# The short chains of the layer norms on GpSimd instead of VectorE, in both layers of an attention and feed-forward kernel

### Which function is being tuned?

```python
x = x + attn0(layernorm(x), c)     # q + tril(c c^T) q, no softmax
x = x + moe(layernorm(x))          # 8 experts, the top 2 of each row, silu(h1) * h2, H = 512
x = x + attn1(layernorm(x), c, c, mask)   # softmax(q c^T / 16, masked rows) c
x = x + ffn(layernorm(x))          # rmsnorm, rounding to 8 bits, ternary weights,
                                   # gelu, H = 1024, twice such a linear layer
layernorm(x) = (x - mean(x)) / sqrt(var(x) + 1e-5)   # over the 256 numbers of a row
```

### What does the change do?

The chains of all batches but the first of each attention move from VectorE to GpSimd, written with the forms of instruction that GpSimd has (one of two tensors or one tensor with two constants), so a chain is 22 instructions instead of 17 (19 for the feed-forward norms, as many as before). GpSimd runs a chain of the first attention between the scatters, a whole chain at a time, each link waiting for the one before. The z of the first eight tiles is made two steps later, that of tiles 8 to 19 one step later, or none at 18 and 19. `scale_gaps` stays where it was. The chains of the feed-forward norm run on GpSimd between the centring of tiles; the last of these chains is run three links at a step.

```diff
+def rsqrt_small(pool, ch, y, w, u, g):
+    ch.link(pool.tensor_scalar(y.bitcast(I32), w.bitcast(I32), -0.5, float(RSQRT_SEED), ALU.mult, ALU.add))
     yield
-    chain.join()
-    chain.post(dve.tensor_scalar(y.bitcast(I32), y.bitcast(I32), -1, RSQRT_SEED, ALU.mult, ALU.add))
+    for more, by, plus in ((None, -0.5, 1.5), (-10.0 / 3.0, 0.375, 1.875)):
+        ch.link(pool.tensor_tensor(u, y, y, ALU.mult))
+        yield
+        ch.link(pool.tensor_tensor(u, u, w, ALU.mult))
+        yield
+        if more is not None:
+            ch.link(pool.tensor_scalar(g, u, more, None, ALU.add))
+            yield
+            ch.link(pool.tensor_tensor(u, u, g, ALU.mult))
+            yield
+        ch.link(pool.tensor_scalar(u, u, by, plus, ALU.mult, ALU.add))
+        yield
+        ch.link(pool.tensor_tensor(y, y, u, ALU.mult))
+        yield
+def variance(pool, ch, st, mean, gap, var, by, plus):
+    ch.post(pool.tensor_tensor(mean, st[:, :, 1], st[:, :, 4], ALU.add))
+    ch.post(pool.tensor_tensor(gap, st[:, :, 1], st[:, :, 4], ALU.subtract))
+    ch.link(pool.tensor_tensor(var, st[:, :, 2], st[:, :, 5], ALU.add))
     yield
-    for _ in range(3):
-        chain.join()
-        chain.post(dve.tensor_tensor(u, y, y, ALU.mult))
-        yield
-        chain.join()
-        chain.post(dve.scalar_tensor_tensor(out=u, in0=u, scalar=-0.5, in1=v, op0=ALU.mult, op1=ALU.mult))
-        yield
-        chain.join()
-        chain.post(dve.scalar_tensor_tensor(out=y, in0=u, scalar=1.5, in1=y, op0=ALU.add, op1=ALU.mult))
-        yield
-
-
+    ch.post(pool.tensor_scalar(mean, mean, 0.5, None, ALU.mult))
+    ch.post(pool.tensor_tensor(gap, gap, gap, ALU.mult))
+    ch.link(pool.tensor_scalar(var, var, by / D, plus, ALU.mult, ALU.add))
+    yield
+    ch.link(pool.tensor_scalar(gap, gap, 0.25 * by, None, ALU.mult))
+    yield
+    ch.link(pool.tensor_tensor(var, var, gap, ALU.add))
+    yield
+VARIANCE_N = 8
 RSQRT_N = 11
...
-        NORM = 17
+        NORM0, NORM = 17, VARIANCE_N + RSQRT_N + 3
+        LINKS = 17
...
-        z_step = {t: t + 7 if t < 8 else t + 9 for t in range(SOON)}
+        z_step = {t: t + 9 if t < 8 else t + 10 for t in range(17)}
+        z_step.update({17: 26, 18: 27, 19: 28})
...
+        def normed(b):
+            return NORM0 + NORM * b
...
+            def norms(b):
+                lo, hi = spans[b]
+                x0, x1, z0, z1 = batches[b]
+                pool.wait_ge(norms_made, normed(b - 1))
+                if x1 > x0:
+                    pool.wait_ge(x_stat, x1)
+                if z1:
+                    pool.wait_ge(x1_stat, z1)
+                ch = Chain(pool, norms_made, normed(b - 1))
+                m, gap, vr, r, u = (a[:, lo:hi] for a in (msum, mdif, var, rst, tmp))
+                for _ in variance(pool, ch, stt[:, lo:hi, :], m, gap, vr, 1.0, LN_EPS):
+                    pass
+                for _ in rsqrt_small(pool, ch, r, vr, u, gap):
+                    pass
+                ch.post(pool.tensor_scalar(m, m, -1.0, None, ALU.mult))
+                ch.link(pool.tensor_tensor(nsc[:, lo:hi], r, unit[:, lo:hi], ALU.mult))
+                ch.post(pool.tensor_tensor(nbi[:, lo:hi], m, nsc[:, lo:hi], ALU.mult))
+                assert ch.n == NORM, ch.n
...
-            for t in range(T):
+            pool.wait_ge(set_up, SET_UP)
+            for s0 in range(T + 1):
+                for b in batch_step:
+                    if batch_step[b] == s0:
+                        norms(b)
+                for t in z_tiles.get(s0 - 1, ()):
+                    scatter(t)
+            norms(len(batches) - 1)
+            for t in range(SOON, T):
...
-            def norms(b):
-                lo, hi = spans[b]
-                x0, x1, z0, z1 = batches[b]
-                if x1 > x0:
-                    dve.wait_ge(x_stat, x1)
-                if z1:
-                    dve.wait_ge(x1_stat, z1)
-                ch = Chain(dve, norms_made, NORM * b)
+            def first_norms():
+                lo, hi = spans[0]
+                dve.wait_ge(x_stat, batches[0][1])
+                ch = Chain(dve, norms_made, 0)
                 s_in = stt[:, lo:hi, :]
                 m, gap, vr, r, u = (a[:, lo:hi] for a in (msum, mdif, var, rst, tmp))
                 ch.post(v.tensor_tensor(m, s_in[:, :, 1], s_in[:, :, 4], ALU.add))
                 ch.post(v.tensor_tensor(gap, s_in[:, :, 1], s_in[:, :, 4], ALU.subtract))
                 ch.post(v.tensor_tensor(vr, s_in[:, :, 2], s_in[:, :, 5], ALU.add))
-                yield
...
-                norm_links = norms(b[0]) if b else iter(())
...
-            norm_links, choice_links = norms(len(batches) - 1), choose(LAST)
+            choice_links = choose(LAST)
...
-        LINKS = 16
+        LINKS0, LINKS = 16, VARIANCE_N + RSQRT_N + 3
+        NORM_N = VARIANCE_N + RSQRT_N
+        def normed(b):
+            return LINKS0 + LINKS * b
...
-                    pool.wait_ge(fnorms, 2 + NORM_N * [t0 <= t < t1 for t0, t1 in NORMED].index(True))
+                    pool.wait_ge(fnorms, 4 + NORM_N * [t0 <= t < t1 for t0, t1 in NORMED].index(True))
...
+                def norms(b):
+                    t0, t1 = NORMS[b]
+                    pool.wait_ge(norms_made, normed(b - 1))
+                    pool.wait_ge(x2_stat, t1)
+                    ch = Chain(pool, norms_made, normed(b - 1))
+                    n = t1 - t0
+                    vr, r, g = (a[:, 0:n] for a in (var, rst, gap))
+                    m, u = (small[:, k, 0:n] for k in range(2))
+                    for _ in variance(pool, ch, stt[:, t0:t1, :], m, g, vr, 1.0, LN_EPS):
+                        pass
+                    for _ in rsqrt_small(pool, ch, r, vr, u, g):
+                        pass
+                    ch.link(pool.tensor_scalar(qsc[:, t0:t1], r, -1.0 / 16.0, None, ALU.mult))
+                    ch.link(pool.tensor_tensor(u, m, qsc[:, t0:t1], ALU.mult))
+                    ch.post(pool.tensor_scalar(qbi[:, t0:t1], u, -1.0, None, ALU.mult))
+                    assert ch.n == LINKS, ch.n
+                def ffn_norms(n):
+                    t0, t1 = NORMED[n]
+                    cols = slice(t0, t1)
+                    pool.wait_ge(x3_stat, t1)
+                    ch = Chain(pool, fnorms, NORM_N * n)
+                    vr, y, u = (a[:, cols] for a in (fvar, frst, ftmp))
+                    yield from variance(pool, ch, st3[:, cols, :], fmean[:, cols], u, vr, 1.0 + RMS_EPS,
+                                        LN_EPS * RMS_EPS)
+                    yield from rsqrt_small(pool, ch, y, vr, u, fgap[:, cols])
+                    assert ch.n == NORM_N
+                for b in range(1, 5):
+                    norms(b)
+                advance(ffn_norms(0), NORM_N)
                 for t in range(R):
                     centre(t)
+                norms(5)
+                advance(ffn_norms(1), NORM_N)
+                advance(ffn_norms(2), NORM_N)
                 for t in range(3):
                     round_x(t)
                     centre(t + R)
+                last_norms = ffn_norms(3)
...
+                    advance(last_norms, 3)
...
-                def norms(b):
-                    part = slice(*NORMS[b])
+                def first_norms():
...
-                        advance(chain, 2)
-                        advance(f, 1)
...
-                CHAIN_AT = {s: b for b, s0 in enumerate((0, 4, 7, 12, 20)) for s in range(s0, s0 + 3)}
-                CHAIN_AT = {s: b + 1 for s, b in CHAIN_AT.items()}
-                FFN_AT = {s: n for n, s0 in enumerate((15, 23, 31)) for s in range(s0, s0 + 5)}
-                coming = [norms(b) for b in range(len(NORMS))]
...
-                def ffn_norms(t0, t1, before):
-                    cols = slice(t0, t1)
-                    ch = Chain(dve, fnorms, before)
-                    m, vr, y, u = (a[:, cols] for a in (fmean, fvar, frst, ftmp))
-                    dve.wait_ge(x3_stat, t1)
...
+                    dve.wait_ge(fnorms, NORM_N * (Q * b // R + 1))
...
-                    advance(normed[3], 2 if s < 12 else NORM_N)
```

More of the change, by code:

```diff
@@ L109, in advance @@
         next(sequence, None)
-def rsqrt_steps(dve, chain, y, v, u):
-    chain.join()
-    chain.post(dve.tensor_scalar(y.bitcast(I32), v.bitcast(I32), 1, None, ALU.logical_shift_right))
+def rsqrt_small(pool, ch, y, w, u, g):
+    ch.link(pool.tensor_scalar(y.bitcast(I32), w.bitcast(I32), -0.5, float(RSQRT_SEED), ALU.mult, ALU.add))
     yield
-    chain.join()
-    chain.post(dve.tensor_scalar(y.bitcast(I32), y.bitcast(I32), -1, RSQRT_SEED, ALU.mult, ALU.add))
-    yield
-    for _ in range(3):
-        chain.join()
-        chain.post(dve.tensor_tensor(u, y, y, ALU.mult))
-        yield
-        chain.join()
-        chain.post(dve.scalar_tensor_tensor(out=u, in0=u, scalar=-0.5, in1=v, op0=ALU.mult, op1=ALU.mult))
-        yield
-        chain.join()
-        chain.post(dve.scalar_tensor_tensor(out=y, in0=u, scalar=1.5, in1=y, op0=ALU.add, op1=ALU.mult))
```

(78 more changed lines are left out.)

28 lines of the change are left out of this document (1 added, 27 removed).

### What does the profiler show before the change?

How to read it: one execution, slowest core, us unless ns; L and a number is a source line. 1 busy time by engine, 2 the same in 40 slices (tenths; PEclk the granted TensorE clock), 3 DMA queues, 4 the chain that set the end, 5 groups by cost and what they waited for, 6 DMA issues and landing times.

```text
span 652.8 us, 17639 instructions
## 1 busy us (share of the span) xinstructions
PE 556.6 (85%) x5888; PEld 472.2 (72%) x5888; DVE 501.8 (77%) x1534; ACT 380.5 (58%) x690; POOL 287.7 (44%) x372
## 2 busy tenths in 40 slices
PE   5897786788987999999999999924788767999997
PEld 5775675687877888999999998923566534666665
DVE  5896769798788877667676666518998587999996
ACT  2475963356756554444444444414568937999995
POOL 1054454004503668888643333340020034887655
PEclk9856555699999999999999999976998978999999
DMA  8999651576662559888756554648983100011112
GB/s 304 395 378 385 248 157 58 128 183 145 188 142 67 141 77 99 97 100 101 91 67 69 72 66 68 111 78 281 323 291 113 51 1 1 22 38 41 50 42 74
DMA packets 103166, 87.23 MB, mean 134 GB/s; under 512 B 55075, under 2 KB 94883, under 8 KB 102054
## 3 DMA queue, kind: packets, MB, share of 16 engines
q1 hardware_dynamic: 89782, 68.27, 36.3%
q0 software_dynamic: 13296, 17.83, 17.4%
HBM read 44.35 MB, written 32.41 MB: 118 GB/s over the span
## 4 chain that ended last, share of the span: by engine, by line
PE 49%; DVE 17%; issue 8%; ACT 7%; DMA 3%; SPq 2%; DVEq 1%; another core or an unknown queue 0%; POOL 0%; ACTq 0%; POOLq 0%
PE banks L784 21%; PE banks L797 11%; PE banks L1865 4%; PE banks L1841 3%; PE banks L1844 2%; PE banks L1855 2%; ACT w_slots L617 2%; DVE w_slots L1008 2%; DMA expert_rows_in<-rows_of_tokens 1%; DVE hidden_T_low L1238 1%; DVE h_rounded L2129 1%; PE banks L1781 1%; DVE hidden_T L1232 1%; DVE ffn_amax L2102 1%; PE banks L1774 1%
## 5 line engine op out<-in xcount | busy, mean ns | idle before, releaser
L784 PE MATMUL banks<-z_turned,w_of_block 128*128 128x128 f16 x3408 | 205.4, 221 | 3.9 <-DVE w_of_block L1224 2.4
L784 PEld LDWEIGHTS banks<-z_turned,w_of_block 128*128 128x128 f16 x3408 | 199.3, 99 | 7.5 <-DVE w_of_block L1224 3.1
L585 POOL DMA_INDIRECT rows_of_tokens<-x_rows,row_tokens x71 | 120.3, 1694 | 83.9 <-ACT x_rows L664 59.4
L577 POOL DMA_INDIRECT z_rows<-z_parts,places_in_regions x64 | 73.1, 1142 | 152.4 <-DVE z_parts L1000 95.3
L1232 DVE SCALAR_TENSOR_TENSOR hidden_T<-banks,blk_scales,silu_T 128x512 f32<-128x512 f32 x71 | 53.2, 750 | 82.4 <-PE banks L784 64.6
L655 ACT ACTIVATE hidden_T_high<-hidden_T 128x512 f16<-128x512 f32 x71 | 44.8, 631 | 118.7 <-DVE hidden_T L1232 89.7
L797 PE MATMUL banks<-w_slots,hidden_T_high 128*128 x568 | 98.6, 274 | 15.4 <-DVE hidden_T_low L1238 15.3
L1224 DVE COPY w_of_block<-w_slots 128x4096 f16 x71 | 87.0, 1226 | 2.6 <-issue 1.3
L797 PE MATMUL banks<-w_slots,hidden_T_low 128*128 x284 | 77.8, 274 | 0.0
L797 PEld LDWEIGHTS banks<-w_slots,hidden_T_high 128*128 128x128 f16 x568 | 53.4, 98 | 27.1 <-issue 19.7
L648 ACT ACTIVATE silu_T<-banks,blk_scales 128x512 f32<-128x512 f32 x71 | 48.6, 684 | 33.1 <-PE banks L784 29.2
(11 more groups left out here) (286 smaller groups left out, 1111.4 us busy)
## 6 DMA issues: line engine op xcount, KB each, us to landing
w_of_block<-in_ctx_and_x_turned SPq DMA_DIRECT2D x16, 512.0 KB
w_slots<-in_w SPq DMA_DIRECT2D x8, 1024.0 KB, 8.6
x_rows<-in_x SPq DMA_DIRECT2D x8, 512.0 KB, 8.0
w_slots<-in_w SPq DMA_DIRECT2D x8, 512.0 KB, 7.2
rows_of_tokens<-x_rows SPq DMA_DIRECT2D x8, 512.0 KB, 4.2
rows_of_tokens<-zero_rows SPq DMA_DIRECT2D x8, 512.0 KB
z_parts<-in_ctx_rows SPq DMA_DIRECT2D x32, 128.0 KB, 3.0
x_rows<-rows_of_tokens SPq DMA_DIRECT2D x8, 512.0 KB, 5.2
```

The costliest lines, as they stand in the source:

```text
L577: pool.indirect_dma_start(z_rows[:, :], bass.IndirectOffsetOnAxis(ap=put_at[:, t, k:k + 1], axis=0), zp[:, t % ZP, :], None).then_inc(scat ...
L585: pool.indirect_dma_start(token_rows[:, :], bass.IndirectOffsetOnAxis(ap=dest[:, j:j + 1], axis=0), X1[:, j % T, :], None, compute_op=ALU. ...
L784: mm = pe.matmul(PS[:, 1 + half + 2 * u, hc * P:(hc + 1) * P], win[:, u, wp, c, at:at + P], zturn[:, j % ZB, k, :], start=(n == 0), stop=( ...
```

### How fast was the old version?

| | before |
|---|---|
| median time | 655.12 us |
| time of the profiled execution | 654.6 us |
| its span in the trace | 652.8 us |
| PE busy | 556.6 us (85%) |
| DVE (VectorE) busy, instructions | 501.8 us (77%), 1534 |
| ACT (ScalarE) busy | 380.5 us (58%) |
| POOL (GpSimd) busy, instructions | 287.7 us (44%), 372 |
| ACT waited for DVE's norm biases, 0 to 125 us | 27.5 us in 6 waits |

### What happened to the run time?

New time over old: 1.0043, so close to no change.

The changed kernel takes 657.75 us in the median of 35 runs (653.93 to 662.79), the kernel before took 655.67 us beside it; the ratio is 1.0043, 95% interval 1.0027 to 1.0059. The forecast was 651.0 us (642 to 661), 4 us faster. The profiled execution took 656.94 us, its span is 655.2 us (652.8 before).

The account below looks back on a forecast made before the run. VectorE was taken to set the pace where the change acts, sharing the limit with transfers in the first attention's earlier steps; 4 us lost there and 8 us gained later gave 4 us faster, 651 us, range 642 to 661.

Parts of the forecast that it names:

- 4 us lost in the first attention: First attention, before the experts can start: step 28 some 2.5 us later, steps 16 and 22 partly hidden; sum 4 us lost.
- 8 us gained behind it: Second attention and feed-forward: near 156 links or 26 us leave VectorE; 7 us and 1 us counted, 8 us gained.
- The pace is set by VectorE where the change acts: Second attention: VectorE busy 9.9 and 9.2 of 10 us; first attention: its last steps too, earlier ones shared with transfers.
- A chain on GpSimd costs 6.5 us: Each moved first-attention chain: 22 links of about 0.25 us plus some 0.05 us before each, 6.5 us on GpSimd.
- Step 28 as a wait plus scatters ahead: First attention, step 28: four scatters, 5 us, then the chain, ending near 111.5 us, some 2.5 us later.
- Steps 16 and 22 lose up to 2 or 3 us each, part of it hidden by transfers: First attention: steps 16 and 22 each lose up to 2 or 3 us more, partly hidden by transfers.
- the last scatters follow the chain: End of the first attention: the last two scatters come after step 28's chain; no separate time given.
- The attention was put at 7: Second attention: about 15 us of links leave the saturated stretch from 455 to 505 us; half counted, 7 us gained.
- The feed-forward network was put at 1: Start of the feed-forward network: its chain leaving VectorE gains 1 us.
- The rival named in the forecast: First attention: five batches hold VectorE for chain plus scatter, 15 to 20 us lost, about 664 us; chance of slower 0.32.

### Why was the prediction wrong in its sign?

The forecast added 4 us lost in the first attention and 8 us gained behind it, and the first of these terms failed. The main cause: in the first attention the chains were moved into an in-order queue that already carried the scatters, while the instruction that uses their result stayed in the same step of VectorE's order. The first expert matmul came 8.7 us later (120.6 to 129.3 us), and the second layer gave back 6.3 us in the same trace. With the scaling of the gaps put two steps later and the last chain put back on VectorE, all other chains left on GpSimd, the kernel took 647.77 us, a ratio to the kernel before of 0.9914 (0.9875 to 0.9953) against 1.0043 (1.0027 to 1.0059) of the change; each of the two alone gave 0.9980 and 0.9992. With the whole first layer as before and the second as changed the ratio was 0.9878 (0.9823 to 0.9934); its median lies 10.1 us under that of the changed kernel, which is what the first layer lost by the medians.

Step by step:

- **The pace is set by VectorE where the change acts: half right.** In the second attention VectorE had 16.1 us less work between the first q and the last output and the stretch became 5.8 us shorter. In the first attention the freed time turned into waits one for one at steps 6 and 10 (2.87 and 2.98 us idle, the gaps scaled at 30.3 and 42.6 us in both kernels), and not because transfers hid it, as the forecast assumed.
- **A chain on GpSimd costs 6.5 us: right.** It took 6.25 us, a link of 0.20 to 0.21 us and 0.08 us before the next. On VectorE the links ran 0.2 us apart. The Trainium skill's GPSIMD Engine Reference, section 4.1 Engine selection, states that an elementwise operation with two inputs is about 2 times slower on GpSimd. These tiles of 4 to 12 columns show 0.20 to 0.21 us for two inputs on GpSimd against 0.16 to 0.17 us on VectorE, a factor of 1.2, so the page's factor does not hold at this size; the rest of the chain's length came from 22 instructions in place of 17 and from the 0.08 us between links.
- **Step 28 as a wait plus scatters ahead: right in its mechanism.** The forecast had the last moments at 100.2 us and the end of the chain at 111.5, 11.3 us apart; in the changed kernel the last moments are there at 106.7 us and the chain ends at 117.6, 10.9 apart. From the start of the last moments to the gaps it took 2.0 us more than before the change (11.3 against 9.3 us); the forecast had put 2.5.
- **Steps 16 and 22 lose up to 2 or 3 us each, part of it hidden by transfers: this is the step that failed.** With 2.5 us for step 28 in a sum of 4, the forecast left 1.5 us for these two steps after the hiding. Nothing was hidden. VectorE stood 5.3 and 5.6 us, and the gaps were scaled 3.2 and then 4.9 us later than before, though the DMA engines were busy 0.99 of the stretch from 60 to 70 us and 0.70 of that from 80 to 90. The 4.9 us are nearly all that the two waits leave (5.1 us) when the 2.9 us that VectorE saves at such a step, by the waits of steps 6 and 10, are taken off each. These 4.9 us, 2.0 us of step 28 and 1.7 us between them make the 8.6 us at the gaps of step 28. In the 1.7 us stands a stall of VectorE, 2.6 us long before and 4.6 us after, whose releaser the profile does not know ("remote"); no run shows whether the change lengthened it:

```profile
95.14 0.17 DVE L877 COPY x_by_gate<-banks 128x16 f32<-128x16 f32 x1 [2.61 <-remote]
```

```profile
101.22 0.17 DVE L911 COPY x_by_gate<-banks 128x16 f32<-128x16 f32 x1 [4.59 <-remote]
```

- **What ends the first attention is not the wait alone: a term left out.** The forecast said that the last scatters follow the chain and gave that nothing in the sum. With every wait at the gaps taken away (gaps scaled two steps later) the first expert matmul still came at 125.2 us. With the chains moved ahead of the scatters the waits fell from 21.1 to 13.1 us and the kernel became slower, 1.0083 (1.0048 to 1.0119), because the last scatter, whose landing the first load of z waits for, ended at 127.0 us instead of 124.0. With the last chain alone taken off GpSimd it ended at 119.1 us and the matmul came 3.6 us sooner.
- **Later z is harmless: not considered.** The later steps of z alone, with all chains on VectorE, gave 0.9961 (0.9923 to 1.0000). So the late scatters do not come from z's steps, and against that kernel the chains in GpSimd's queue delay the first expert matmul by 11.1 us.
- **The second layer gains 8 us: right within the noise.** It was 6.3 us in the trace, and 7.3 us by the medians with the first layer as before. The attention was put at 7 and gave 5.8: from the first q to the last output it lasts 85.2 and 85.1 us in the two traces with VectorE's chains and 79.0 to 80.9 us in the six with GpSimd's. The feed-forward network was put at 1 and gave 1.0. The forecast had 15 us of chains leave the attention and counted half; of the 16.1 us less work measured, 10 went into other waits: VectorE's idle time for the scores of TensorE rose from 9.9 to 19.4 us between 440 and 560 us.

```profile
DVE neg_scores L1956 <- PE banks L1774: 9.9, 10, 1.8
```

```profile
DVE neg_scores L1985 <- PE banks L1816: 19.4, 18, 2.5
```

The first row is the kernel before, the second the changed one (who <- for whom: us, times, longest): the same instruction waits longer, on the engine that is next in line. The range of 642 to 661 us held the time, but through its width alone; the sign was lost by a first-attention term of 4 us where 8.7 were measured. The rival named in the forecast, each of the five batches holding VectorE for GpSimd's chain and the scatter ahead of it (15 to 20 us lost, about 664 us), is the mechanism that was seen, at less than its full price: the first two batches cost nothing, and the three others took 3.2, 1.7 and 2.0 us.

What stays open: how the loss is split exactly. By the first expert matmul of single executions the waits are worth 4.1 us and the last chain's place in the queue 3.6 us, of 8.7; the ratios give 0.6% and 0.5%, with intervals of about 0.3% each. The two overlap in the traces: with both changes the first expert matmul came at 125.0 us, hardly sooner than with the later gaps alone (125.2). That kernel was profiled in its slowest execution, so its trace could not confirm the 4 us by which its ratio lies under that of the later gaps alone (0.9914 against 0.9980). Single executions also differ behind the first expert matmul: in the six traces with the changed second layer 522.2 to 528.5 us follow it, so the ends of two traces can differ by some us without a cause in the first attention.

### What carries over to other kernels?

Before moving a chain to an idle engine, look for its consumer in the order of the engine that is relieved: where it stayed in the same step, as here, the work only turned into a wait, of the slower engine's length and of what stood ahead in its queue. Then look at what the "idle" engine's queue still has to deliver in order: here the last chain pushed the scatters that the next stage waits for, and it was worth keeping that one chain on the busy engine. An engine's mean busy share (44% here) says neither.

### What did the runs show of the hardware that was not expected?

- On GpSimd an instruction of 4 to 12 columns on 128 partitions mostly took 0.19 to 0.25 us, with two inputs or one, and a link that waits for the one before started 0.08 us after its end: 0.29 us a link, where VectorE's links of 0.16 to 0.17 us ran 0.2 us apart. The Trainium skill's GPSIMD Engine Reference tells, section 2.1 Instruction dispatch, that consecutive instructions of GpSimd are no barrier between its cores, and that one which reads partitions another core wrote just before needs a wait on the producer's semaphore. Here every instruction that reads the result of an earlier one of its chain stands behind such a wait, and no run without it was made.
- Single links took longer, 0.37 to 0.44 us: `vars` at step 16 and `mean_sums` at step 22, which read the moments with a stride, but also one at step 10 and one at step 28 that do not. At the other steps before 120 us the strided reads took 0.20 to 0.23 us. Why was not tried.
- An indirect transfer of the 128 rows of a tile occupied GpSimd for 0.96 us in most of the rows, and the next started 0.30 us later.
- A stall of VectorE around steps 25 and 26, whose releaser the profile does not know, was in six of the eight traces and differed from run to run (2.6 us before, 4.6 us after, 2.6 to 5.3 us in all). What it is was not tried.
